# Two of every 72 gathered edge tiles moved from GpSimd to the DMA queues of SyncE and ScalarE, with a ring of eight groups

### What is the reference?

```python
h = x @ W
norm = dinv[src] * dinv[dst]
agg = segment_sum(h[src] * norm[:, None], dst)
agg = agg + bias
y = layernorm(agg) * ln_gamma + ln_beta
x = relu(y) + x
```

### What does the change do?

In the fourth edge stage, the fourth tile of every group whose number leaves 6 when divided by 18 is gathered by SP, and of every group that leaves 15 by ACT (after its 98 scalings). These are 23 and 22 tiles, two of every 72; POOL issues the other 1,567. SP or ACT loads the 128 source numbers of the tile into one partition (`numbers_of`, one tile ahead), reads them into registers eight at a time, and issues 128 DMAs of one row each, all counted on one semaphore, into one of two buffers (`extra`). It begins a tile as soon as the sum of the one before the last is done.

The ring of gathered rows grows from four groups to eight. POOL's wait is now on `s_sum`, PE's products of the group eight places earlier, and there is none for the first eight groups (before, the first gather waited for DVE's clearing of `ACC`). DVE makes the one-hots of group n (three buffers), and then adds group n - 2, after all four of its products. The four products of a group share one PSUM bank, with four such banks. PE waits for the group's rows, and ahead of the fourth product of a helped group for the 128 rows of SP or ACT.

```diff
-                R = 4
+                R = 8
+                RS = 3
                 rows = sb("rows3", [P, R, U, C])
-                hot = sb("hot3", [P, 2, U, P])
+                hot = sb("hot3", [P, RS, U, P])
+                EVERY = 18
+                firsts_of = (("sp", 6), ("act", 15))
+                extra = {key: sb("rows3" + key, [P, 2, C]) for key, _ in firsts_of}
+                numbered = {key: sb("index3" + key, [1, 2, P], I32) for key, _ in firsts_of}
...
+                def own_gather(eng, key, at):
+                    groups = list(range(at, EDGE_GROUPS, EVERY))
+                    def numbers_of(j):
+                        eng.dma_start(numbered[key][:, j % 2, :], a["src_rows"][groups[j] * U + U - 1:groups[j] * U + U, :]).then_inc(s_number[key][j % 2], 16)
+                    numbers_of(0)
+                    for j, n in enumerate(groups):
+                        if j + 1 < len(groups):
+                            numbers_of(j + 1)
+                        if j > 1:
+                            eng.wait_ge(s_sum, (groups[j - 2] + 1) * U)
+                        eng.wait_ge(s_number[key][j % 2], 16 * (j // 2) + 16)
+                        for p in range(0, P, 8):
+                            _, sources = nc.values_load_multi_w_load_instructions(
+                                numbered[key][0:1, j % 2, p:p + 8], engines=(eng.engine,), min_val=0, max_val=N - 1,
+                                skip_runtime_bounds_check_because="a src is a node number")
+                            for k in range(8):
+                                eng.dma_start(extra[key][p + k:p + k + 1, j % 2, :], table3[bass.ds(sources[k], 1), :]).then_inc(s_extra[key][j % 2], 16)
...
-                psS = ps("psS3", [P, 4, 512])
+                psS = ps("psS3", [P, 4, U, P])
...
                     def _(sp):
...
+                        own_gather(sp, *firsts_of[0])
                         sp.wait_ge(s_index, 16)
...
                     def _(pool):
...
-                            pool.wait_ge(s_done, n + 1)
+                            if n >= R:
+                                pool.wait_ge(s_sum, (n - R + 1) * U)
                             pool.nop(nofuse=True)
-                            for u in range(U):
+                            for u in range(tiles_of(n)):
...
                     def _(act):
...
+                        own_gather(act, *firsts_of[1])
...
+                        def adds(n):
                             firsts = windows(dve, n * U)
                             for u in range(U):
-                                dve.wait_ge(s_sum, n * U + (u + 1))
+                                dve.wait_ge(s_sum, (n + 1) * U)
+                                if n * U + u > 0:
+                                    dve.wait_ge(s_free, n * U + u)
...
+                        for n in range(EDGE_GROUPS):
+                            one_hots(hot[:, n % RS, :, :], n, numbers).then_inc(s_hot, 1)
+                            if n > 1:
+                                adds(n - 2)
...
                     def _(pe):
...
+                            pe.wait_ge(s_rows[n % R], 16 * gathered_by(n))
+                            if n >= 4:
+                                pe.wait_ge(s_free, (n - 3) * U)
                             for u in range(U):
+                                own = rows[:, n % R, u, :]
+                                if u >= tiles_of(n):
+                                    key, j = helper(n), n // EVERY
+                                    pe.wait_ge(s_extra[key][j % 2], 16 * P * (j // 2 + 1))
+                                    own = extra[key][:, j % 2, :]
+                                nc.tensor.matmul(psS[:, n % 4, u, :], own, hot[:, n % RS, u, :], start=True, stop=True).then_inc(s_sum, 1)
```

More of the change, by code:

```diff
@@ L170, in build @@
         gathered0, scattered1 = pool_sems("gathered0_", 3), pool_sems("scattered1_", U)
-        gathered2, gathered3 = pool_sems("gathered2_", 4), pool_sems("gathered3_", 4)
+        gathered2, gathered3 = pool_sems("gathered2_", 4), pool_sems("gathered3_", 8)
         K = sb("K", [P, CEND])
@@ L1596, in build @@
                 sb, ps, sem = alloc(st)
-                R = 4
-                last = EDGE_GROUPS - 1
+                R = 8
+                RS = 3
                 index = sb("index3", [P, T], I32)
                 rows = sb("rows3", [P, R, U, C])
-                hot = sb("hot3", [P, 2, U, P])
-                psS = ps("psS3", [P, 4, 512])
+                hot = sb("hot3", [P, RS, U, P])
+                EVERY = 18
+                firsts_of = (("sp", 6), ("act", 15))
+                extra = {key: sb("rows3" + key, [P, 2, C]) for key, _ in firsts_of}
@@ new lines, in build, with helper, tiles_of @@
+                numbered = {key: sb("index3" + key, [1, 2, P], I32) for key, _ in firsts_of}
+                s_number = {key: sem("s_number_e3" + key, 2) for key, _ in firsts_of}
+                s_extra = {key: sem("s_extra_e3" + key, 2) for key, _ in firsts_of}
+                def helper(n):
+                    for key, at in firsts_of:
+                        if n % EVERY == at:
+                            return key
+                    return None
+                def tiles_of(n):
+                    return U if helper(n) is None else U - 1
@@ new lines, in gathered_by @@
+                def gathered_by(n):
+                    return sum(tiles_of(m) for m in range(n % R, n + 1, R))
+                def own_gather(eng, key, at):
[15 more added lines that the diff above has]
+                                eng.dma_start(extra[key][p + k:p + k + 1, j % 2, :], table3[bass.ds(sources[k], 1), :]).then_inc(s_extra[key][j % 2], 16)
+                    for r in range(2):
+                        eng.wait_ge(s_extra[key][r], 16 * P * uses(len(groups), 2, r))
@@ L1603, in build @@
+                psS = ps("psS3", [P, 4, U, P])
                 numbers = ps("psK3", [P, 512])[:, 0:P]
-                s_chain, s_hot, s_sum, s_free, s_done = (sem(n + "_e3") for n in ("s_chain", "s_hot", "s_sum", "s_free", "s_done"))
+                s_chain, s_hot, s_sum, s_free = (sem(n + "_e3") for n in ("s_chain", "s_hot", "s_sum", "s_free"))
                 s_rows = gathered3
@@ L1628, in _ @@
                         for r in range(R):
-                            pool.wait_ge(s_rows[r], 16 * U * uses(EDGE_GROUPS, R, r))
+                            pool.wait_ge(s_rows[r], 16 * gathered_by(EDGE_GROUPS - 1 - (EDGE_GROUPS - 1 - r) % R))
                     @block.scalar
@@ L1673, in _ @@
-                        for n in range(R * (TN // TG), EDGE_GROUPS):
-                            add(n, n // R, n % R)
+                                dve.wait_ge(s_sum, (n + 1) * U)
+                                if n * U + u > 0:
+                                    dve.wait_ge(s_free, n * U + u)
+                                total = ACC[:, 0, bass.ds(firsts[u], P)]
+                                nc.vector.tensor_tensor(total, total, psS[:, n % 4, u, :], ALU.add).then_inc(s_free, 1)
@@ new lines, in _ @@
+                        for n in range(EDGE_GROUPS):
+                            one_hots(hot[:, n % RS, :, :], n, numbers).then_inc(s_hot, 1)
+                            if n > 1:
+                                adds(n - 2)
+                            g, r = divmod(n, 4)
+                            at = slice(g * TG, (g + 1) * TG)
+                            if n == 0:
+                                dve.wait_ge(s_rowsB, 48)
+                            if g < TN // TG and r == 1:
+                                dve.wait_ge(s_own, g + 1)
+                                nc.vector.tensor_tensor(own[:, at, :], own[:, at, :], rowsB[:, 0, :].unsqueeze(1).to_broadcast([P, TG, C]), ALU.add)
+                            if g < TN // TG and r == 3:
+                                dve.wait_ge(s_gate, g + 1)
+                                nc.vector.tensor_tensor(X[:, at, :], X[:, at, :], hn[:, at, :], ALU.add)
@@ L1676, in _ @@
+                        adds(EDGE_GROUPS - 2)
+                        adds(EDGE_GROUPS - 1)
                     @block.tensor
                     def _(pe):
-                        def sums(n, g, r):
+                        for n in range(EDGE_GROUPS):
                             pe.wait_ge(s_hot, n + 1)
-                            pe.wait_ge(s_rows[r], 16 * U * g + 16 * U)
+                            pe.wait_ge(s_rows[n % R], 16 * gathered_by(n))
+                            if n >= 4:
+                                pe.wait_ge(s_free, (n - 3) * U)
@@ L1681, in sums @@
                             for u in range(U):
-                                pe.wait_ge(s_free, n * U + (u + 1))
-                                nc.tensor.matmul(psS[:, u, 0:P], rows[:, r, u, :], hot[:, r % 2, u, :], start=True, stop=True).then_inc(s_sum, 1)
-                        straight(EDGE_GROUPS, R, sums)
+                                own = rows[:, n % R, u, :]
```

(1 more changed line is left out.)

### What did one profiled run look like?

How to read it: one execution, slowest core, us unless ns; L and a number is a source line. 1 busy time by engine, 2 the same in 40 slices (tenths; PEclk the granted TensorE clock), 3 DMA queues, 4 the chain that set the end, 5 groups by cost and what they waited for, 6 DMA issues and landing times. The chain is left out here.

```text
span 9769.0 us, 131915 instructions
## 1 busy us (share of the span) xinstructions
PE 5251.1 (54%) x29478; PEld 4598.8 (47%) x29478; DVE 6386.4 (65%) x17574; ACT 1742.2 (18%) x3229; POOL 7216.1 (74%) x6460
## 2 busy tenths in 40 slices
PE   2334343435555555555555488888888544444443
PEld 1333333334544444555555377777777433333333
DVE  4667676676777776666666588888888533333334
ACT  2222222222222222111111111111111200000001
POOL 3777777772888888888888477777777577777775
PEclk5555555556555555555555699999999655555555
DMA  5555554442666677777777422222222222222221
GB/s 138 129 122 125 129 127 115 113 116 67 109 109 109 110 112 112 110 109 109 110 112 112 98 56 56 57 57 56 56 56 56 55 53 53 53 53 53 53 53 52
DMA packets 1095241, 861.72 MB, mean 88 GB/s; under 512 B 408856, under 2 KB 931359, under 8 KB 1094342
## 3 DMA queue, kind: packets, MB, share of 16 engines
q0 software_dynamic: 386880, 427.12, 25.5%
q1 hardware_dynamic: 677244, 314.33, 14.2%
q10 hardware_dynamic: 30652, 115.04, 3.5%
HBM read 706.10 MB, written 149.64 MB: 88 GB/s over the span
## 5 line engine op out<-in xcount | busy, mean ns | idle before, releaser
L1288 POOL DMA_INDIRECT sums<-sumrows,index x1612 | 2523.0, 1565 | 671.7 <-issue 321.2
L672 POOL DMA_INDIRECT rows<-table,index x1612 | 1611.3, 1000 | 626.2 <-issue 485.2
L1625 POOL DMA_INDIRECT rows<-table,index x1612 | 1525.0, 946 | 569.3 <-issue 490.9
L1429 POOL DMA_INDIRECT rows<-table,index x1612 | 1545.1, 959 | 514.9 <-issue 390.0
L1683 PE MATMUL psS<-hot,rows 128*128 128x128 f32 x3224 | 824.7, 437 | 1210.8 <-issue 1145.9
L1683 PEld LDWEIGHTS psS<-hot,rows 128*128 128x128 f32 x3224 | 717.8, 328 | 1317.7 <-issue 1267.5
L1256 PE MATMUL psX<-same,hotW 128*128 128x128 f32 x3224 | 816.1, 433 | 969.0 <-DVE hotW L1159 968.4
L1658 DVE TENSOR_TENSOR ACC<-ACC,psS 128x128 f32 x1612 | 465.9, 289 | 1204.1 <-PE psS L1683 1090.9
L1256 PEld LDWEIGHTS psX<-same,hotW 128*128 128x128 f32 x3224 | 706.0, 322 | 1093.8 <-DVE hotW L1159 1093.4
L1265 PE MATMUL psV<-win,mix 128*128 128x129 f32 x3224 | 799.0, 425 | 346.2 <-ACT mix L1222 341.2
L1520 PEld LDWEIGHTS psS<-hot,mid 128*128 128x128 f32 x6448 | 868.6, 196 | 37.9 <-issue 4.7
(11 more groups left out here) (303 smaller groups left out, 9561.7 us busy)
## 6 DMA issues: line engine op xcount, KB each, us to landing
win<-table SPq DMA_DIRECT2D x1612, 64.5 KB
srow<-src_f SPq DMA_DIRECT2D x403, 256.0 KB, 4.4
rows<-table,index POOLq DMA_INDIRECT x4836, 2.5
HN<-rel_f ACTq DMA_DIRECT2D x102, 512.0 KB, 4.4
relB<-rel_f ACTq DMA_DIRECT2D x102, 512.0 KB, 4.4
er<-limbs SPq DMA_DIRECT2D x1632, 3.0 KB
sums<-sumrows,index POOLq DMA_INDIRECT x1612
ACC<-edge_marks SPq DMA_DIRECT2D x204, 96.0 KB
```

The source lines that it names most:

```text
L672: nc.gpsimd.indirect_dma_start(out=rows[:, r, k, :], out_offset=None, in_=table0[:, :], in_offset=bass.IndirectOffsetOnAxis(ap=index[:, n ...
L1288: nc.gpsimd.indirect_dma_start(out=sums1[u][:, :], in_=sums[:, s, u, :], in_offset=None, compute_op=ALU.add, out_offset=bass.IndirectOffse ...
L1429: nc.gpsimd.indirect_dma_start(out=rows[:, n % R, u, :], out_offset=None, in_=table2[:, :], in_offset=bass.IndirectOffsetOnAxis(ap=index[: ...
L1625: nc.gpsimd.indirect_dma_start(out=rows[:, n % R, u, :], out_offset=None, in_=table3[:, :], in_offset=bass.IndirectOffsetOnAxis(ap=index[: ...
```

### What were the times without the change?

| | us |
|---|---|
| median of 3 runs | 9762.43 |
| lowest, highest | 9762.04, 9766.0 |
| profiled execution, time | 9770.85 |
| profiled execution, span from first to last instruction | 9769.0 |

### What did the forecast say?

POOL's issuing of gathers, 1.251 us apart, was taken as the bound. The terms -56.3 + 4.4 - 2.2 + 1.0 gave -53.1 us; against the median of 9762.43 the forecast was 9709 us, range 9702 to 9740.

### Faster or slower?

Run time went down by 0.53%.

The changed kernel takes 9713.76 us (median of 5 runs, 9700.36 to 9725.89), against 9762.43 before (5 runs, 9761.87 to 9768.65). The ratio is 0.9947, with a 95% interval of 0.9936 to 0.9958: 0.53% faster. The medians differ by 48.7 us. The forecast was 9709, in a range of 9702 to 9740. The profiled execution took 9712.61 us.

The account below looks back on a forecast made before the run.

Parts of the forecast that it names:

- What bounds: Fourth edge stage: POOL's own issuing sets the pace, 1.251 us from one gather to the next; the others wait.
- The 45 gathers: Middle of the fourth edge stage: 45 tiles leaving POOL at 1.251 us each save 56.3 us.
- the first wait: Near the stage's start: POOL waits once for the sum with SP's first tile, 4.4 us more (bounds 1.7 and 13.3).
- A tile at 70.9: SP's gathering of one tile: 128 rows at 0.50 plus 16 reads at 0.43, 70.9 us.
- 87.6: POOL's time in us for 18 groups, 70 gathers at 1.251; SP and ACT must each gather one tile within it.
- ACT at SP's price: ACT's row gathering: with no such DMA of ACT in the trace, its rows were taken to cost what SP's do.
- The single row of 0.564: An ACT DMA onto a single partition, L425; at its price a tile would cost 102.5 us, over 87.6.
- The start: Before the stage's first gather: without the wait for the clearing of the sums, 2.2 us less (bounds 0 and 2.2).
- The end: After the last gather: DVE's additions wait for all four products instead of following one by one, 1.0 us more.
- The row queue: Rival: ACT's rows cost so much that ACT sets the stage's pace and POOL waits; about 10020 us, 12%.
- lengthen beside the rows: Rival: POOL's gathers take longer while SP and ACT issue rows; 9792 us, or 9750 at half of it, 8%.
- a DMA engine that filled up: Rival: all rows go through one of the 16 DMA engines; at 0.40 us a row about 10050 us, 4%.

### Why was the prediction right?

**What bounds.** Right: POOL's own issuing. Between the first gather and the last, the ring alone gave 3 us, with 45 gathers off POOL it was 53, and with 57 off, longer reads and the additions put later 74.

**The 45 gathers, -56.3.** The middle piece is 53.0 less. Of the difference 1.0 is the first wait, 4.2 the gathers held up by additions (ten over 1 us with 4.6 us too much, before three with 0.4); the rest, -1.9, fits a pace of 1.249 in place of 1.251, which the kernel with the ring alone shows too. Why the gathers became a few ns shorter with the new ring and order was not found.

**A tile at 70.9.** Measured 66. Two terms were wrong and made up for each other in part: a row follows a row after 0.41 us, not 0.50 (some 12 us less a tile), and a read of eight costs 0.8, not 0.43 (some 6 more). Both the tile as forecast and the tile as measured stay under 87.6, so nothing but the first wait rests on it. The step that was wrong is to count the read once for eight at the price of four; the trace's row misled. The Trainium skill, "DMA: Bandwidth & Descriptors", section "Latency and other measured facts", gives a floor of about 600 ns for such a read, and the estimate from it, 0.3 us more per read, was nearer to the measured read of eight, 0.785 us. As a floor it is not borne out: reads of four took 0.301 us in the earlier stages and 0.557 here.

**ACT at SP's price.** Right: 0.224 and 0.225 us. The single row of 0.564 was no measure of it.

**The first wait, +4.4.** The times as written, 7755.4 and 7751.1, give 4.3. Measured 1.0, below the lower bound of 1.7, mainly since the tile's issues took 66.2 and not 70.9. The tile's own lower bound, 68.2, had the row at 0.479, the fastest of the trace before, and that was not a bound.

**The start, -2.2.** -2.7. The wait for the clearing is gone, as said. The other 0.5 is `index`, which landed 4.4 us after the stage's first DMA and not 4.9; in the eleven traces without that wait it took 4.3 to 5.2 us, so this part is chance.

**The end, +1.0.** +2.4, and not by the mechanism named. DVE's last addition did come later, 6.5 us after the last gather in place of 5.7, but POOL's drain ended later still, at 10.1. I had taken the last addition for the stage's end; in the kernel before, the drain had already been behind it (9707.5 against 9705.5), and the row stood in the trace.

**The rivals.** The row queue is real and sharp: after the first wait no cost with one tile in 18 groups, 10 of the 15 us of further gain lost in the stage with 14, 324 us on the stage with 12 (2302.1 against 1977.9). With reads of eight its point lies near 67 us a tile. The gathers did not lengthen beside the rows (medians 0.945 and 0.947); what lengthened single ones were DVE's additions. Nothing shows a DMA engine that filled up: rows kept 0.225 us to issue with one tile in 12 groups, where both queues hardly paused, and a row went as one packet of 512 bytes and one of 4. In that run, from 7690 to 9900 us, the packets of the two queues took 0.4% of the 16 engines' time each, by estimate 13% of one engine's if one took them all.

So the sum of 53.1 against 53.3 is closer than its terms, which is luck: first gather to last came out 1.1 better than the two terms for it, the start 0.5 better, the end 1.4 worse.

### What carries over to other kernels?

When an engine paces a stage by issuing and not by moving data, read its start-to-start time, not its busy share, and hand work to idle queues up to the point where a helper's period meets the pace; measure the helper's period with the very instructions it will issue, since here a row followed a row after 0.41 us where its neighbours in the trace gave 0.48 to 0.52, and a read of eight cost nearly twice what was taken for it. Stop a little short of that point: at equality, with one tile in 14 groups, the first lateness was never made up and came back at the end. In these runs a wide VectorE addition of two SBUF operands held up every gather that began under it with more than 0.13 us to go; such additions belong where the gathers do not set the pace, or right behind a gather's start. Here that was worth some 4 us.

### What did the runs show that was not expected?

A read into registers took 0.56 us for four numbers, 0.79 for eight and 1.23 for sixteen on SP, some 0.06 per number on top of 0.33; fewer, larger reads won here. POOL's drain behind its last gather lasted 4.298 us before, 7.320 in three executions of the changed kernel, 2.338 with the ring alone, 8.872 with the ring of four and 3.808 with one tile in 14 or 12 groups. It goes with POOL's own program: 7.320 also with reads of four and with the additions moved, and 3.808 in all three kernels with one tile in 14 groups, whatever SP, ACT and DVE did. What fixes it was not found. In the changed kernel it ended 3.6 us behind DVE's last addition, with the ring of four 5.2, and that time of the stage's end stays open.
